# First expert layer of a routed FFN: the matmul's column count read from a shape register

## The edit

The eight token counts, clamped to 1 to 320, are written as integers to `NCI`. TensorE loads each into a register and from it fills one shape register per expert. In the first round each matmul of the first layer takes the shape of its moving operand and of its output from that register, so that it moves as many columns as the expert has tokens. The evictions, the second layer, the gathers and the scatters still cover 320 rows. Further rounds keep 320 columns. The program is built with the class `bacc.Bacc` in place of `bass.Bass`.

```diff
-    nc = bass.Bass("TRN2", target_bir_lowering=False)
+    nc = bacc.Bacc("TRN2", target_bir_lowering=False)
...
+        NCF = S("NCF", [P, NE], F32); NCI = S("NCI", [P, NE], I32)
...
+            columns = [e.shape_register(ei) for ei in range(NE)]
+
+            def count_columns():
+
+                one, count = e.alloc_register("one"), e.alloc_register("count")
+                e.reg_mov(one, 1)
+                e.wait_ge(vCN, 1)
+                for ei in range(NE):
+                    e.reg_load(count, NCI[0:1, ei:ei + 1])
+                    e.move_shape([columns[ei]], [[(one, count), (one, one), (one, one), (one, one)]])
...
                     for kc in range(DC):
-                        mm = e.matmul(PS[:, MID + m % NMID, 0:COLS], w1[:, kc, (k % 8) * P:(k % 8 + 1) * P],
-                                      XGF[:, eg % 2, kc, :], start=(kc == 0), stop=(kc == DC - 1))
+                        sums, toks = PS[:, MID + m % NMID, 0:COLS], XGF[:, eg % 2, kc, :]
+                        if r == 0:
+                            sums, toks = (a.shape_from_register(columns[ei]) for a in (sums, toks))
+                        mm = e.matmul(sums, w1[:, kc, (k % 8) * P:(k % 8 + 1) * P], toks,
+                                      start=(kc == 0), stop=(kc == DC - 1))
...
+            count_columns()
             experts(0)
             further_rounds(e, experts)
...
-            e.tensor_copy(CMX[:], RM2[:]).then_inc(vCN, 1)
+            step(e.tensor_copy(CMX[:], RM2[:]))
+            step(e.tensor_scalar(NCF[:], CNF[:], 1.0, float(COLS), ALU.max, ALU.min))
+            e.tensor_copy(NCI[:], NCF[:]).then_inc(vCN, 1)
```

More of the change, by code:

```diff
@@ L4 @@
 import concourse.mybir as mybir
+import concourse.bacc as bacc
 from concourse.bass_utils import run_bass_kernel_spmd
```

## What the kernel has to compute

```python
def _L0_ffn_ref(x, Wr, br, W1, b1, W2, b2):
    D_MODEL, D_FF, N_EXP = 1024, 4096, 8
    logits = xf @ Wr.T + br
    expert_idx = jnp.argmax(logits, axis=-1)
    h = jax.nn.relu(jnp.einsum('td,efd->etf', xf, W1) + b1[:, None, :])
    y = jnp.einsum('etf,efd->etd', h, W2) + b2[:, None, :]
    out = y[expert_idx, jnp.arange(xf.shape[0])]

x = x + _L0_attn_ref(_layernorm(x), W_q, b_q, W_k, b_k, W_v, b_v, W_o, b_o)
x = x + _L0_ffn_ref(_layernorm(x), Wr, br, W1, b1, W2, b2)
```

## Baseline

| | before |
|---|---|
| time, median of 3 runs | 2727.75 us (2725.1 to 2727.87) |
| span of the profiled execution, slowest of 8 cores | 2724.7 us (the cores 2719.0 to 2724.7) |
| TensorE matmul busy | 2173.3 us, 80% |
| ScalarE busy | 2049.7 us, 75% |
| VectorE busy | 552.8 us, 20% |
| L530, first expert layer, x2048 in all | from 2131.6 to 2676.7 us of the span |
| DMA, mean | 121 GB/s |

### One profiled run, no edit

How to read it: one execution, slowest core, us unless ns; L and a number is a source line. 1 busy time by engine, 2 the same in 40 slices (tenths; PEclk the granted TensorE clock), 3 DMA queues, 4 the chain that set the end, 5 groups by cost and what they waited for, 6 DMA issues and landing times.

```text
span 2724.7 us, 29653 instructions; the slowest of 8 cores (2719.0 to 2724.7 us)
## 1 busy us (share of the span) xinstructions
PE 2173.3 (80%) x9896; PEld 730.1 (27%) x9896; DVE 552.8 (20%) x1263; ACT 2049.7 (75%) x2714; POOL 147.1 (5%) x202
## 2 busy tenths in 40 slices
PE   5877777878777877878677877767676799999998
PEld 2212121212111222112111212101011455555554
DVE  4322122222111222212122211101011211111111
ACT  2999999999999999999999999999997111111110
POOL 0000000000000000000100000000000111111101
PEclk9787686757677676767686758655565899999999
DMA  9999999999999999999700000030000588887874
GB/s 197 126 110 119 119 125 122 122 122 120 114 127 118 125 120 120 117 121 116 97 20 1 20 1 20 8 128 12 0 12 16 184 259 261 269 264 262 270 259 121
DMA packets 38877, 329.79 MB, mean 121 GB/s; under 512 B 8720, under 2 KB 9552, under 8 KB 26432
## 3 DMA queue, kind: packets, MB, share of 16 engines
q0 software_dynamic: 16000, 156.41, 48.5%
q1 hardware_dynamic: 22000, 171.30, 18.6%
q10 hardware_dynamic: 720, 0.08, 0.0%
HBM read 449.05 MB, written 157.63 MB: 223 GB/s over the span
## 4 chain that ended last, share of the span: by engine, by line
ACT 48%; PE 37%; issue 12%; DVE 1%; DMA 1%; another core or an unknown queue 0%; ACTq 0%; POOL 0%; DVEq 0%; SPq 0%; POOLq 0%
ACT EA L576 22%; ACT EB L576 21%; PE PS L510 10%; PE PS L530 10%; PE PS L459 8%; PE PS L288 4%; ACT EA L572 2%; ACT EB L572 2%; PE PS L415 1%; PE PS L309 1%; PE PS L390 1%; DMA XA<-x 1%; PE PS L493 0%; PE PS L405 0%
## 5 line engine op out<-in xcount | busy, mean ns | idle before, releaser
L459 PE MATMUL PS<-AR 64*128 64x512 bf16 x4096 | 1089.0, 519 | 455.4 <-ACT EA L576 245.5
L576 ACT ACTIVATE EA<-PS 128x1536 bf16<-128x1536 f32 x580 | 957.9, 1652 | 23.1 <-PE PS L459 22.2
L576 ACT ACTIVATE EB<-PS 128x1536 bf16<-128x1536 f32 x580 | 859.0, 1481 | 32.9 <-PE PS L459 27.3
L459 PEld LDWEIGHTS PS<-AR 64*128 64x128 bf16 x4096 | 171.3, 99 | 1141.8 <-issue 1139.6
L624 ACT ACTIVATE AR<-PS,B1C 128x320 bf16<-128x320 f32 x128 | 67.5, 527 | 472.7 <-PE PS L530 472.7
L288 PE MATMUL PS<-XLT,WR 128*128 128x512 bf16 x768 | 293.0, 470 | 8.9 <-DVE SA L767 3.9
L510 PE MATMUL PS<-WR,AR 128*128 128x512 bf16 (+1 forms) x1248 | 231.6, 380 | 6.8 <-ACT AR L624 6.8
L530 PE MATMUL PS<-AR,WR 128*128 128x320 bf16 x1600 | 221.6, 301 | 0.8 <-DVE AR L868 0.8
L530 PEld LDWEIGHTS PS<-AR,WR 128*128 128x128 bf16 x1600 | 157.1, 98 | 64.8 <-issue 3.0
L576 ACT ACTIVATION_READ_ACCUMULATOR EB<-PS 128x1 f32 x580 | 138.0, 238 | 0.0
L576 ACT ACTIVATION_READ_ACCUMULATOR EA<-PS 128x1 f32 x580 | 136.6, 236 | 0.0
(11 more groups left out here) (115 smaller groups left out, 1113.8 us busy)
## 6 DMA issues: line engine op xcount, KB each, us to landing
w1b<-w1t POOLq DMA_DIRECT2D x64, 1024.0 KB, 19.3
w2b<-w2t POOLq DMA_DIRECT2D x64, 1024.0 KB, 19.4
WR<-w2b SPq DMA_DIRECT2D x26, 2048.0 KB, 12.7
WR<-w1b SPq DMA_DIRECT2D x25, 2048.0 KB, 9.7
XA<-w1b SPq DMA_DIRECT2D x7, 2048.0 KB, 9.2
XA<-w2b SPq DMA_DIRECT2D x6, 2048.0 KB, 14.0
XA<-x SPq DMA_DIRECT2D x16, 512.0 KB, 54.3
XR<-x SPq DMA_DIRECT2D x16, 512.0 KB, 43.6
```

The lines of the kernel that those rows point to most:

```text
L459: mm = e.matmul(PS[:, (n % 2) * 4 + i, :], kb[w % 2][hp:hp + 64, gb // 2, t0 * P:(t0 + 1) * P], QB[w % 2][hp:hp + 64, ga // 2, :], start=T ...
L576: e.activation(EO[n % 2][:, 0:size * 512], scores, AF.Exp, accum_out=ZC[:, w % 2, r, i:i + 1]).then_inc(aE, 1)
```

## Expected

From about 2130 us to the end TensorE was taken as the limit, busy 79.02 of 80 us at full clock. 2727.75 - 54.6 (columns) + 3 (2 register loads and small steps, 1 extra wait) = 2676 us, range 2665 to 2712.

## Timing with the edit

New time over old: 0.9678, so faster.

The changed kernel takes 2639.8 us (median of 4 runs, 2636.67 to 2641.39), the kernel before 2727.3 (4 runs, 2725.1 to 2727.87): 87.5 us less, a ratio of 0.9678 with a 95% interval of 0.9664 to 0.9691. The forecast was 2676 us in a range of 2665 to 2712. The direction was right, and the gain was 36 us larger than forecast, outside the range.

The account below looks back on a forecast made before the run.

Parts of the forecast that it names:

- the gain is the columns': Experts' first layer: 256 instead of 320 columns saves 26.7 ns a matmul, 54.6 us for 8 experts, all on the path.
- floor from the weight loads: Experts' first layer: weight loads should stay hidden, a transpose with its load taking 69 ns, well under 110 ns a matmul.
- The 74 us that the forecast took for one expert: Experts: one expert takes about 74 us and would take 67, raising the DMA share from 0.78 to about 0.86.
- operands with a shape in a register may issue more slowly: First-layer matmuls, rival: at 200 ns each about 2859 us, at 125 ns about 2707; slower had chance 0.17.
- the register loads hide under the first gather, at 2 us: Ahead of first expert: eight register loads and shape moves, mostly beside the first gather, and small VectorE steps add 2 us.
- some wait for weights appears: Experts' weight ring: with DMA share rising to about 0.86 some wait may appear; 1 us allowed for extra wait.
- the class changes waits elsewhere "by little": Whole program: the other class that builds it may change waits elsewhere, by little; no term in the sum.

## Looking back

### Why the forecast of the columns was right and the total wrong

**Main cause.** The forecast was 2676 us, 52 us below the kernel before, from columns alone. The change took 87.5 us off (2727.3 to 2639.8) by two causes that have nothing to do with each other. With `bacc.Bacc` in place of `bass.Bass` alone, and all matmuls at 320 columns, the kernel took 2691.6 us: 36 us less. The columns gave the other 52 us. By the median core (the median span over the cores of all runs) it is 36 us on the same chip, and 54.

**That the gain is the columns': this held, but only for the experts.** The forecast took the matmul as columns at 2.4 GHz plus 3 ns, 256 columns on average, and so 54.6 us less over 2048 matmuls. The trace of the kernel before shows that rate: at full granted clock, from start to start, its second layer takes 215.8 ns for a matmul of 512 columns (64 of them from 2677.99 to 2691.80 us on core 7) and its first layer 135.9 for one of 320. That is 0.416 ns a column, 2.4 columns in a ns, and leaves 2.8 of the 135.9 ns. In the profile the busy time of the 2048 matmuls fell from 283.6 to 228.6 us, by 55.0, or from 138.5 to 111.6 ns each; the 131072 columns fewer (64 in each of 2048 matmuls, on average) are 54.5 us at 0.416 ns. Between the class alone and the whole change, the stretch from the first to the last matmul of that layer went from 542.8 to 488.7 us, 54.1 less. The mechanism and its size stand. The fastest 256 matmuls of the profiled core took 25.49 us, 99.6 ns each, and no floor from the weight loads shows: the columns alone account for the 55.0 us. The 74 us that the forecast took for one expert were read too large: from one expert's first such matmul to the next expert's it was 72.6 us, and the sum did not use it. The kernel before took 545.2 us for the stretch, and these other 2.4 us are the class's too: between an expert's first and second layer TensorE stood 0.96 to 0.97 us in all experts but the first, and 0.66 to 0.67 with the class alone and with the whole change.

**That operands with a shape in a register may issue more slowly: this did not occur.** With 320 in every register the kernel took as long as with the class alone, and 256 matmuls took 34.88 us against 34.89. The forecast gave a slower kernel a chance of 0.17, mainly for this cost, which no row had shown either way.

**That the register loads hide under the first gather, at 2 us: held, and it was less.** From the end of the last exponential to the first matmul of the experts it was 32.7 us with the class alone and 33.3 with the loads (medians of the cores).

**That some wait for weights appears: held, a little larger.** The forecast allowed 1 us and a DMA share of 0.86. The share was 0.94 in the same stretch. The last expert's second layer takes its chunks of tokens one after the other, so it needs all four pieces of its weights already for the first chunk; there TensorE waited once for a piece. The chain of waits of the changed kernel there:

```profile
2560.05 19.32 PE PS L546 x192
...
2579.39 19.45 DMA XA<-w2b
2598.88 17.24 PE PS L523 x79
```

19.45 us is the piece's whole way behind work that TensorE did meanwhile; its own groups show what it cost, 1.9 us idle ahead of L523. A further saving in this layer would probably meet that wait; no run tried it.

**That the class changes waits elsewhere "by little": this is the step that failed.** It was given no term in the sum, and the range reached only 11 us below the forecast, where the class alone took off 36 us. The experiments show what the class changes. First, most waits ahead of an instruction are no longer instructions of their own (5456 semaphore instructions executed on a core before, 582 after). On VectorE, steps that depend on each other start 0.27 to 0.29 us apart instead of 0.34 to 0.36. ScalarE begins 1.06 us after the first of its score matmuls instead of 1.12. Attention runs through ScalarE's exponentials: from the start of the first to the end of the last it was 2042 us before and 2012 with the class alone. With separate waits put back on the three compute engines of the class-alone kernel, 20 of its 36 us came back (median core 2685 to 2705 us). Put back on one engine alone, and compared on the same chip, they cost 6 us on TensorE, 4 on ScalarE and 1 on VectorE. So the 20 us are not one bottleneck, and some 9 of them appear only when all three engines have separate waits. Second, the class loads ScalarE's function table once, where the kernel before loads it six times, four of them at conditional blocks in attention; with a single load written into the kernel before, the median core gained 5 us.

The traces show what a separate wait costs, 0.07 us more per dependent step on VectorE and 0.06 us at an exponential that waits for its scores, and that a table load takes 1283 ns. What happens inside an engine in those 0.06 to 0.07 us they do not show.

**What stays open.** Waits and table loads account for 25 of the 36 us that the class saves in the median core. With the class changed and waits separate on all five engines the kernel was still 11 us below the kernel before with one table load, and all of it lies in attention (2028 against 2039 us from the start of the first exponential to the end of the last). What still differs between their traces is little: 31 semaphore instructions on VectorE and one on TensorE, 25 register moves and 2 branches on a core. Whether these hold the rest was not tested. The granted clock of TensorE during attention differs as well: 0.678 of full speed before, 0.680 with one table load, 0.686 with separate waits on five engines, 0.690 on three, 0.694 with the class alone. Whether it rose because TensorE stood less, or is itself a part of the gain, no run separates.

What could have been read beforehand: the kernel before has ScalarE idle for 56 us ahead of exponentials, waiting for score matmuls, and 48% of its chain is ScalarE in attention with 12% "issue". So attention was a place where cheaper waits could pay, and the diff rebuilt every wait in the program. The size could not be worked out from that page, but a term with a wide range was due.

### What to carry to other kernels

Read a changed line that builds the whole program as a change to every stage, and ask which stages run at the pace of a dependent chain; price it separately, and run it alone first. When a matmul's moving side is padded, its columns can be cut to a count read at run time through a shape register, here at no cost in issue (34.88 against 34.89 us for 256 matmuls of 320 columns) and with the full gain down to 99.6 ns a matmul. How far below that it goes on was not measured; the DMA share had risen from 0.78 to 0.94 by then. Where waits stand as instructions of their own ahead of short dependent steps, let the instruction carry them: here it was 0.07 us a step on VectorE, and 20 us in all on the three compute engines.

### What the runs showed of the hardware

- A matmul whose output and moving shapes come from a register runs at the rate of one with the shape in the instruction: 34.88 against 34.89 us for 256 of 320 columns. In the profile such a shape is printed with 0 columns, and the duration of one (274 ns) must not be taken for its pitch (111.6 ns).
- A wait as an instruction of its own adds about 0.07 us to each dependent step on VectorE (0.34 against 0.27 us, 0.36 against 0.29) and 0.06 us to the start of an exponential that waits for its scores (0.73 against 0.67 us after the start of the last score matmul).
- The gap that a profile shows ahead of an exponential can mislead. At the same exponential it was 0.74 us in the kernel before and 0.61 with the class alone, but the end of the accumulator read ahead of it was drawn later by as much. Core 1, the kernel before, then the class alone:

```profile
327.72 0.27 ACT L576 ACTIVATION_READ_ACCUMULATOR EA<-PS 128x1 f32 x1
328.73 1.45 ACT L576 ACTIVATE EB<-PS 128x1536 bf16<-128x1536 f32 x1 [0.74 <-PE PS L459]
```

```profile
319.42 0.39 ACT L577 ACTIVATION_READ_ACCUMULATOR EA<-PS 128x1 f32 x1
320.43 1.45 ACT L577 ACTIVATE EB<-PS 128x1536 bf16<-128x1536 f32 x1 [0.61 <-PE PS L460]
```

From start to start it is 1.01 us in both. With separate waits on ScalarE alone the gap was 0.68 us, and start to start 1.02. For the same reason the fall of ScalarE's idle time on the page, from 56.0 to 34.6 us, is not the measure of what attention gained: the durations drawn for its exponentials rose with it (means 1652 and 1481 ns to 1687 and 1514) while attention took 28 us less. Idle time on the page is a hint; starts are what counts.
